# Causal masking of the first attention moved from a mask product on TensorE to a selection on GpSimd

**Profiler page.** How to read it: one execution, slowest core, us unless ns; L and a number is a source line. 1 busy time by engine, 2 the same in 40 slices (tenths; PEclk the granted TensorE clock), 3 DMA queues, 4 the chain that set the end, 5 groups by cost and what they waited for, 6 DMA issues and landing times.

```text
span 413.4 us, 9678 instructions
## 1 busy us (share of the span) xinstructions
PE 318.2 (77%) x3010; PEld 192.7 (47%) x3010; DVE 307.9 (74%) x838; ACT 264.4 (64%) x501; POOL 230.9 (56%) x449
## 2 busy tenths in 40 slices
PE   0047366497799899999999999999787578566883
PEld 0024244264465465665655665665443234234453
DVE  6432362759899687889997978897885574999983
ACT  2124153355577488789777876777465347988993
POOL 6257465838585557769656676235424113566534
PEclk9996796888899899999999999999996789999999
DMA  3675774976655738658757577623413400001111
GB/s 101 203 210 131 223 212 105 271 204 168 169 152 172 219 86 237 187 167 225 201 159 212 147 209 193 166 57 92 108 57 94 90 2 1 2 17 36 39 52 63
DMA packets 73137, 56.20 MB, mean 136 GB/s; under 512 B 5376, under 2 KB 62592, under 8 KB 73088
## 3 DMA queue, kind: packets, MB, share of 16 engines
q1 hardware_dynamic: 68896, 50.87, 44.8%
q10 hardware_dynamic: 4192, 4.73, 4.5%
HBM read 36.45 MB, written 18.87 MB: 134 GB/s over the span
## 4 chain that ended last, share of the span: by engine, by line
PE 45%; DMA 16%; DVE 12%; issue 9%; ACT 8%; SPq 6%; POOL 3%; ACTq 0%; POOLq 0%; DVEq 0%
DMA q<-max_t 8%; PE ps_u L1186 6%; PE ps_st L1155 6%; PE ps_s L1140 5%; DMA k<-k_parts 5%; PE ps_ff L1256 4%; PE ps_st L1122 3%; PE ps_st L1126 3%; PE ps_u L1169 3%; DVE max L1801 3%; PE ps_s L1104 2%; PE ps_t L1284 2%; PE ps_s L1108 2%; SPq L616 2%; DMA k_parts<-k_split 2%
## 5 line engine op out<-in xcount | busy, mean ns | idle before, releaser
L1801 DVE TENSOR_REDUCE max<-ps_s 128x2 f32<-128x512 f32 (+1 forms) x192 | 127.1, 685 | 49.0 <-PE ps_s L1108 28.0
L1507 ACT ACTIVATE p<-ps_st 128x512 f32<-128x512 f32 x128 | 71.9, 596 | 23.6 <-PE ps_st L1155 15.6
L1497 ACT ACTIVATE p<-ps_st 128x512 f32<-128x512 f32 x64 | 37.2, 597 | 30.3 <-PE ps_st L1126 29.9
L1140 PE MATMUL ps_s<-k,q 96*128 96x256 bf16 x256 | 51.2, 284 | 5.6 <-DMA k<-k_parts 3.2
L1155 PE MATMUL ps_st<-q,k 98*128 98x256 bf16 x256 | 48.0, 288 | 4.9 <-ACT p L1507 3.1
L1186 PE MATMUL ps_u<-p,v 128*32 128x256 f32 x512 | 39.5, 422 | 3.4 <-POOL v L874 3.4
L1122 PE MATMUL ps_st<-mask_k,ident_bf 128*128 128x512 bf16 x64 | 26.9, 421 | 18.3 <-DMA q<-max_t 17.5
L1155 PEld LDWEIGHTS ps_st<-q,k 98*128 98x128 bf16 x256 | 21.8, 102 | 20.9 <-issue 6.4
L1140 PEld LDWEIGHTS ps_s<-k,q 96*128 96x128 bf16 x256 | 20.3, 100 | 22.8 <-issue 10.9
L923 POOL TENSOR_SCALAR var<-mv 128x1 f32<-128x1 f32 x32 | 7.3, 229 | 41.8 <-DVE mv L1890 34.1
L1284 PE MATMUL ps_t<-ident_bf,q_split 128*128 128x128 bf16 x128 | 12.8, 259 | 21.6 <-POOL q_split L897 21.6
(11 more groups left out here) (147 smaller groups left out, 798.3 us busy)
## 6 DMA issues: line engine op xcount, KB each, us to landing
k_parts<-k_split SPq DMA_DIRECT2D x16, 512.0 KB, 4.1
q<-q_parts SPq DMA_DIRECT2D x32, 256.0 KB, 3.8
k<-k_parts SPq DMA_DIRECT2D x32, 256.0 KB, 3.6
kv_in<-in_kv SPq DMA_DIRECT2D x16, 256.0 KB, 3.7
q_parts<-q_t SPq DMA_DIRECT2D x16, 256.0 KB, 3.7
q<-q_parts SPq DMA_DIRECT2D x32, 128.0 KB, 3.9
k<-k_parts SPq DMA_DIRECT2D x32, 128.0 KB, 3.6
q_parts<-q_split SPq DMA_DIRECT2D x16, 256.0 KB, 2.8
```

The lines of the kernel that those rows point to most:

```text
L1140: last = pe.matmul(out_[:, f * D:(f + 1) * D], q1[0:STK, odd, h * D + f * P:h * D + (f + 1) * P], k1[0:STK, odd, h * D:(h + 1) * D], start ...
L1497: act.activation(p0[:, g, :], ps_st[bank_of(ST_BANKS, f"s0t{g}")][:, :], ACT.Exp, scale=SCALE).then_inc(exp0_done[g], 1)
L1507: act.activation(p1[:, h, :], ps_st[bank_of(ST_BANKS, f"s1t{h}")][:, :], ACT.Exp, scale=SCALE).then_inc(exp1_done[h], 1)
L1801: dve.tensor_reduce(out_, src, AX.X, ALU.max, negate=True).then_inc(done, 1)
```

**Timings so far.**

| | before |
|---|---|
| time, median of 3 runs (lowest to highest) | 412.84 us (410.18 to 413.76) |
| profiled execution: its own time, its span | 415.81 us, 413.4 us |
| TensorE products busy | 318.2 us, 77% |
| VectorE busy | 307.9 us, 74% |
| ScalarE busy | 264.4 us, 64% |
| GpSimd busy | 230.9 us, 56% |
| chain that ended last, by engine | PE 45%, DMA 16%, DVE 12%, issue 9%, ACT 8%, SPq 6%, POOL 3% |

**Computes.**

```python
def _L0_xattn_ref(query, key, value):          # query: layernorm(x); key, value: ctx_2048
    ...                                        # 16 heads, one chunk of 128 keys
    scores = jnp.einsum('bhqd,bhkd->bhqk', q, kj) * SCALE
    causal = j0 + k_off > q_idx
    scores = jnp.where(causal[None, None], -jnp.inf, scores)
    ...                                        # softmax over the keys, product with the values

x = x + _L0_xattn_ref(_layernorm(x, axis=-1), ctx_2048, ctx_2048)
x = x + _L0_ffn_ref(_layernorm(x, axis=-1), ...)               # dense layer and top-2 LoRA experts
x = x + _L1_xattn_ref(_layernorm(x, axis=-1), ctx_2048, ctx_2048, L1_xattn_gamma)  # 8 heads, no mask
x = x + _L1_ffn_ref(_layernorm(x, axis=-1), ...)               # quantised MLP, 256 to 1024 to 256
return x
```

**Modification.**

`mask_k` and its product in `scores0_t` go. A new step `mask0` on GpSimd sets the exponentials above the diagonal to zero in place, group by group, and `pv0` waits for it instead of for the exponential. The query-major scores keep their mask product. The first `body` below is GpSimd's list, the second ScalarE's; the change of the wait between them is in `pv0`. The orders of steps in all lists of all engines, some stage offsets of the MLP and the orders of groups are changed as well.

```diff
+MASK0 = (4, 4, 4, 4)
...
+MASK0_UNITS = MASK0, ((1, 2, 0, 3), (1, 2, 0, 3), (1, 2, 0, 3))
...
-        mask_k = sb("mask_k", [P, G, P], BF16)
...
-            step.done(pool.affine_select(out=mask_k[:, :, :], in_=mask_k[:, :, :], compare_op=ALU.is_ge, fill=MASKED, base=0,
-                               pattern=[[0, G], [1, P]], channel_multiplier=-1))
...
+            def mask0(t, g):
+
+                b = at(t, MASK0[g])
+                if b is None:
+                    return
+                pool.wait_ge(exp0_done[g], b + 1)
+                kept = p0[:, g, :].rearrange("p (j q) -> p j q", j=G)
+                pool.affine_select(out=kept, in_=kept, compare_op=ALU.is_ge, fill=0.0, base=0, pattern=[[0, G], [1, P]],
+                                   channel_multiplier=-1).then_inc(masked0, 1)
...
             def body(t, odd):
                 q1_mid(t)
+                k_rest_(t, odd)
                 q1_low(t)
-                place_v0(t, odd)
-                k_rest_(t, odd)
-                place_v1(t, odd)
                 k_mid(t)
+                mask0(t, 1)
+                place_v0(t, odd)
+                mask0(t, 2)
                 rstd1_(t)
                 k_low(t)
+                mask0(t, 0)
+                mask0(t, 3)
                 q0_rest(t)
+                place_v1(t, odd)
+                rstd2_(t)
                 q0_mid(t)
-                rstd2_(t)
                 x1b_(t)
...
                 out_ = ps_st[bank_of(ST_BANKS, f"s0t{g}")]
-                pe.matmul(out_[:, :], ident_bf[:, :], mask_k[:, :, :].rearrange("p g k -> p (g k)"), start=True,
-                          stop=False, skip_group_check=True)
                 for j in range(G):
                     c = (g * G + j) * P
-                    last = pe.matmul(out_[:, j * P:(j + 1) * P], k0[0:STM, odd, c:c + P], q0[0:STM, odd, c:c + P], start=False,
-                                     stop=(j == G - 1), skip_group_check=True)
+                    last = pe.matmul(out_[:, j * P:(j + 1) * P], k0[0:STM, odd, c:c + P], q0[0:STM, odd, c:c + P], start=(j == 0),
+                                     stop=True, skip_group_check=True)
...
-                pe.wait_ge(exp0_done[g], b + 1)
+                pe.wait_ge(masked0, b * 4 + in_turn(MASK0_UNITS, b).index(g) + 1)
...
             def body(t, odd):
...
                 copy_gated(t)
-                norm0(t)
                 exp0(t, 1)
                 exp0(t, 2)
+                copy_q0(t)
                 exp1(t, 3)
+                exp1(t, 2)
                 norm0_high(t)
-                copy_q0(t)
-                exp1(t, 2)
                 exp0(t, 0)
+                exp0(t, 3)
                 norm1(t)
                 copy_max1(t)
-                exp0(t, 3)
+                norm0(t)
                 copy_xh1(t)
```

More of the change, by code:

```diff
@@ L150 @@
 S0T_UNITS = S0T, ((1, 2, 0, 3), (1, 2, 0, 3), (1, 2, 0, 3))
-S1T_UNITS = S1T, ((1, 4, 0, 3, 2, 5, 7, 6), (1, 6, 4, 0, 3, 2, 7, 5), (1, 6, 4, 0, 3, 2, 7, 5))
-PV0_UNITS = PV0, ((1, 3, 2, 0), (1, 2, 3, 0), (1, 2, 0, 3))
-PV1_UNITS = PV1, ((3, 1, 2, 0), (1, 0, 3, 2), (1, 0, 3, 2))
+S1T_UNITS = S1T, ((4, 2, 3, 0, 6, 5, 1, 7), (1, 6, 4, 0, 3, 2, 7, 5), (1, 6, 4, 0, 3, 2, 7, 5))
+PV0_UNITS = PV0, ((2, 1, 0, 3), (1, 2, 0, 3), (1, 2, 0, 3))
+PV1_UNITS = PV1, ((1, 0, 2, 3), (0, 1, 2, 3), (0, 1, 3, 2))
 MAX0_UNITS = MAX0, ((2, 3, 0, 1), (2, 3, 0, 1), (3, 2, 1, 0))
 MAX1_UNITS = MAX1, ((6, 5, 2, 0, 1, 3, 7, 4), (5, 6, 2, 0, 1, 3, 7, 4), (5, 6, 2, 0, 1, 3, 7, 4))
-EXP1_UNITS = EXP1, ((1, 5, 4, 6, 2, 0, 3, 7), (7, 5, 1, 6, 4, 0, 3, 2), (7, 5, 1, 6, 4, 0, 3, 2))
+EXP1_UNITS = EXP1, ((2, 0, 7, 1, 4, 5, 3, 6), (7, 5, 1, 6, 4, 0, 3, 2), (7, 5, 1, 6, 4, 0, 3, 2))
+MASK0_UNITS = MASK0, ((1, 2, 0, 3), (1, 2, 0, 3), (1, 2, 0, 3))
 S_BANKS = (("s1_6", S1[6]), ("s1_2", S1[2]), ("s1_0", S1[0]), ("s1_1", S1[1]), ("s1_3", S1[3]), ("s1_7", S1[7]), ("s1_4", S1[4]), ("s0_2", S0[2]), ("s0_3", S0[3]), ("s0_0", S0[0]), ("s0_1", S0[1]), ("s1_5", S1[5]))
@@ L165 @@
 MV3 = 16
-RMS = 17
-XN = 17
+RMS = 18
+XN = 16
 AMAX_IN = 18
@@ L170 @@
 SCALE_IN = 18
-DEQUANT_IN = 20
+DEQUANT_IN = 19
 ROUND_IN = 20
-QUANT_IN = 20
+QUANT_IN = 21
 TURN_IN = 23
@@ L179 @@
 SCALE_HID = 25
-DEQUANT_HID = 27
+DEQUANT_HID = 28
 ROUND_HID = 27
@@ L185 @@
 DOWN = 28
-SCALE_OUTPUT = 30
-ADD_OUTPUT = 29
+SCALE_OUTPUT = 29
+ADD_OUTPUT = 30
 GELU = (26, 25)
@@ L200 @@
 W_BATCH = 9 - FF
-WARM_ZEROED, MASKS_ZEROED, V0_ONES, K0_ONES, V1_ONES, K1_ONES = 1, 5, 6, 7, 8, 9
-CONSTS = 9
+WARM_ZEROED, MASKS_ZEROED, V0_ONES, K0_ONES, V1_ONES, K1_ONES = 1, 4, 5, 6, 7, 8
+CONSTS = 8
 X_GROUPS = ((0, 1), (1, 2), (2, 4), (4, 6), (6, 10), (10, NB))
@@ L458, in program @@
         exp0_done = [sem(f"exp0_done{g}") for g in range(H0 // G)]
+        masked0 = sem("masked0")
         pv0_done = sem("pv0_done")
@@ L747, in fill @@
             def fill(t, odd):
+                load_kv(t, odd)
                 rows1(t, odd)
-                load_kv(t, odd)
                 store_k(t)
@@ L756, in fill @@
                 load_k1(t, odd)
+                store_q0(t)
                 load_q1(t, odd)
-                store_q0(t)
             def body(t, odd):
@@ L765, in body @@
                 rows0(t, odd)
-                load_v1(t, odd)
                 load_k0(t, odd)
                 store_q1(t)
+                load_v1(t, odd)
                 load_k1(t, odd)
@@ L773, in drain @@
             def drain(t, odd):
+                store_k(t)
+                rows1(t, odd)
+                load_k0(t, odd)
+                rows0(t, odd)
+                store_q0(t)
+                store_q1(t)
                 load_kv(t, odd)
-                store_q0(t)
-                rows1(t, odd)
+                load_q0(t, odd)
+                load_k1(t, odd)
+                load_q1(t, odd)
                 load_v1(t, odd)
[L778 to L784, removed]
                 store_out(t)
@@ L1000, in body @@
                 k_low(t)
+                if t == 5:
+                    rstd0_group(4)
+                mask0(t, 1)
+                mask0(t, 2)
                 q0_rest(t)
+                mask0(t, 0)
+                mask0(t, 3)
+                rstd2_(t)
                 q0_mid(t)
+                place_v1(t, odd)
+                x1b_(t)
+                if t == 2:
+                    rstd0_group(2)
+                k_high(t, odd)
+                q0_low(t)
+                q1_rest(t)
+                if t == 1:
+                    rstd0_group(1)
+            def body(t, odd):
+                q1_mid(t)
+                k_rest_(t, odd)
+                q1_low(t)
+                k_mid(t)
+                mask0(t, 1)
+                place_v0(t, odd)
+                mask0(t, 2)
+                rstd1_(t)
+                k_low(t)
+                mask0(t, 0)
+                mask0(t, 3)
+                q0_rest(t)
+                place_v1(t, odd)
                 rstd2_(t)
+                q0_mid(t)
                 x1b_(t)
+                q0_low(t)
                 if isinstance(t, int) and t == 8:
                     rstd0_group(5)
-                q0_low(t)
                 q1_rest(t)
@@ L1065, in drain @@
                 k_rest_(t, odd)
-                place_v0(t, odd)
                 q1_mid(t)
-                dequant_in(t)
                 q1_low(t)
                 k_mid(t)
+                mask0(t, 1)
+                k_low(t)
                 rstd1_(t)
-                q0_rest(t)
-                x1b_(t)
+                mask0(t, 2)
+                dequant_hid(t)
+                place_v0(t, odd)
+                mask0(t, 0)
+                mask0(t, 3)
                 keep_amax_in(t)
-                dequant_hid(t)
                 place_v1(t, odd)
-                k_low(t)
                 rstd2_(t)
                 keep_amax_hid(t)
+                q0_rest(t)
                 q0_mid(t)
+                rms_(t)
+                add_output(t)
+                x1b_(t)
+                q0_low(t)
                 k_high(t, odd)
-                rms_(t)
                 q1_rest(t)
-                add_output(t)
-                q0_low(t)
+                dequant_in(t)
             rstd0_group(0)
@@ L1298, in fill @@
             def fill(t, odd):
-                pv1(t, 1, 1)
-                pv1(t, 0, 1)
+                scores1_t(t, odd, 4)
                 scores1(t, odd, 6)
                 turn_u0(t)
-                scores1_t(t, odd, 1)
                 scores1(t, odd, 0)
                 scores1(t, odd, 2)
-                scores1_t(t, odd, 4)
+                scores0_t(t, odd, 1)
                 turn_gated(t)
-                scores0_t(t, odd, 1)
+                scores1_t(t, odd, 2)
                 scores1(t, odd, 1)
-                pv1(t, 1, 0)
-                scores1_t(t, odd, 0)
+                pv1(t, 0, 1)
                 scores0_t(t, odd, 2)
+                scores1_t(t, odd, 3)
                 scores1(t, odd, 3)
+                pv1(t, 0, 0)
                 turn_q0(t)
```

(188 more changed lines are left out.)

20 lines of the change are left out of this document (removed).

**Outcome.** Faster: a run takes 1.2% less time than it did.

| | after | before |
|---|---|---|
| time, median of 4 runs (lowest to highest) | 407.19 us (406.64 to 409.72) | 412.97 us (410.18 to 413.76) |
| profiled execution: its own time, its span | 406.64 us, 404.8 us | 415.81 us, 413.4 us |

The ratio, an estimate from all executions, is 0.9878 with a 95% interval of 0.983 to 0.9925: 1.2% faster. The two medians are 5.8 us apart. The two spans differ by 8.6 us, but the profiled execution of before took 2.8 us more than its median and that of after 0.5 us less, so about 3 us of the 8.6 belong to these executions.

The account below looks back on a forecast made before the run. TensorE was taken to bound the full-overlap stretch. Removed products lower its floor some 10%, with VectorE then longest; about half, 4.5% over some 150 us, saves 7 us: 406 us predicted, range 399 to 417.

Parts of the forecast that it names:

- TensorE is the fullest engine at full overlap: From 160 to 260 us, TensorE was taken as busy 48.6 and 49.0 of 50 us, ahead of VectorE and GpSimd.
- That it alone sets the pace there: Where all stages overlap, TensorE was said to bound the kernel, being full for some 150 us.
- Each product is worth 380 ns, 4.6 us in 50: At full overlap, 12 removed mask products in 50 us were to free 4.6 of TensorE's 48.6 us.
- the floor: Lowest time of the full-overlap stretch, set by its longest engine; claimed to fall some 10%, not more.
- A selection takes 0.64 us: Each of 64 added GpSimd selections was priced at 0.64 us, 7.7 us in 50, bringing GpSimd to about 43.5.
- VectorE becomes the longest, and about half of the freed time is kept: At full overlap VectorE, unchanged at 45.2 us, leads; about half the 10% counts, 4.5% over 150 us: 7 us.
- The gain is won in the full stretch, and filling and draining feel only the orders: Gain of 7 us placed where TensorE is full; before about 110 and after about 310 us only orders matter.
- The other side, that a GpSimd late in its queue makes the others wait, 419 us: GpSimd delivers key splits and reciprocal deviations late, transfers and normalisations wait: 419 us; slower by over 1% had 0.18.

**Why the prediction was right, and where its sum was off.**

The main cause first: TensorE no longer does the 64 mask products. With those products alone taken out and all orders left as they were, and nothing masking instead, the kernel took 406.8 us beside 411.8 (ratio 0.986), a gain like that of the change (0.988). In the new orders the selections that replace them cost nothing measurable, and the new orders save nothing by themselves: with them and the old product the kernel took 419.1 us beside 411.8. So the forecast named the right cause; where on the span the time is saved is not where it put it, and the nearness of 406 to 407.2 us is in part luck, as the steps below show.

*TensorE is the fullest engine at full overlap: right. That it alone sets the pace there: not borne out.* From 155 to 200 us it is busy 44.9 of 45 us before. A piece of that stretch in the chain of waits before (start us, us, what) is TensorE without a gap:

```profile
189.42 1.51 PE ps_ff L1256 x4
190.94 0.16 PE ps_t L1230
191.10 0.33 PE ps_s L1140 x2
191.42 0.60 PE ps_u L1186 x8
192.02 0.54 PE ps_st L1155 x4
```

Yet with a twentieth of this work gone the batches do not follow each other faster there; the table below has the times.

*Each product is worth 380 ns, 4.6 us in 50: a mis-sized term.* 380 ns is the length of the record. Records on TensorE overlap, and the next product starts 0.22 us after a mask product, so three batches free 2.6 us in 50, not 4.6, and all 64 free 14 us. TensorE's busy time from 155 to 200 us before, and from 147 to 192 us after (about the same three batches, 45 us each), went from 44.9 to 42.6 us, 2.3 less and near the 2.6. The forecast hardly hangs on it: with 2.6 TensorE would keep 46.0 of 50 us and stay above VectorE's 45.2, the floor would be 8% lower instead of 10%, and half of that over 150 us is 6 us instead of 7. The Trainium skill, "TensorE: Matmul & The Clock Gate", section "Back-to-back issue gap", gives about 216 ns for 512 columns at the higher clock as the isolated gap; the 0.22 us here agrees. The 131 ns which that section gives for a sustained stream is not what this stream shows.

*A selection takes 0.64 us: right.* It measured 638 ns, in f32 and in place.

*VectorE becomes the longest, and about half of the freed time is kept: the share was a guess that came near.* The forecast was 4.5%, about half of 10%, over 150 us: 7 us. Measured are 5.8 of the 14 us freed, about two fifths. VectorE is the busiest from 160 to 210 us (47.7 against TensorE's 47.4) and not from 210 to 260 us (43.1 against 45.3). TensorE's mask products are no longer what limits the gain: with the other 64 mask products left out too (the row maxima then taken over all keys), the kernel took 408.9 us beside 415.1, ratio 0.984, no further gain that the intervals resolve. It isn't the selections either, since without any masking of the transposed scores the changed kernel took 408.3 us beside 411.8, ratio 0.985. And the share is not a constant: in the new orders, from the old product to none, the kernel went from 419.1 to 408.3 us, so there 10.8 of the 14 us were kept. A piece of the chain of the changed kernel at full overlap runs through VectorE's list of maxima, residual sums and norms:

```profile
157.63 0.41 DVE xs L2041
158.04 0.60 DVE max L1821
158.64 0.38 DVE x L1893
159.02 0.06 DVE max L1821
159.08 0.46 issue
159.54 0.41 DVE stats L1901
```

That VectorE's list is what now sets the pace was read from this chain and from its 47.7 of 50 busy us; no run made VectorE's work shorter, so it is argued, not shown.

*The gain is won in the full stretch, and filling and draining feel only the orders: not borne out by the traces.* Start of the residual sum of the first attention, by batch counted from 0 (VectorE timeline of each kernel; one execution each):

| us at batch | 0 | 3 | 6 | 9 | 13 | end of span |
|---|---|---|---|---|---|---|
| before | 45.0 | 96.5 | 150.9 | 197.5 | 261.8 | 413.4 |
| after | 43.9 | 94.9 | 143.1 | 190.0 | 254.9 | 404.8 |
| old orders, no mask product, no selection | 43.9 | 93.3 | 143.0 | 189.9 | 252.3 | 403.1 |
| new orders, mask product | 45.9 | 96.4 | 146.8 | 194.4 | 261.6 | 416.3 |
| new orders, no mask product, no selection | 44.3 | 95.6 | 145.0 | 191.4 | 258.1 | 408.7 |

From batch 6 to 13, the full stretch (151 to 262 us before), before takes 111 us and after 112. The 28 products of these seven batches held 6 us of TensorE's queue, at 0.22 us each; taking them out alone gives 1.7 us there in the old orders (111.0 to 109.3) and 1.7 in the new ones (114.8 to 113.2). So, by these single executions, something besides TensorE holds the batches to nearly the same pace; what, no run shows.

After has most of its lead by batch 6 (7.8 of 8.6 us), and 1.1 us of it by batch 0, while the pipeline fills. There a mask product stood between the DMA of the row maxima and the first exponential, and at a granted clock of 0.50 (33.9 to 38.4 us) it held back the next product by 0.38 us:

```profile
33.90 0.58 PE L1122 MATMUL ps_st<-mask_k,ident_bf 128*128 128x512 bf16 x1 [3.79 <-DMA q<-max_t]
34.28 0.63 PE L1126 MATMUL ps_st<-q,k 98*128 98x128 bf16 x4
```

The sum had put the products of this part at nothing. From batch 3 to 6 before takes 18.1 us a batch and after 16.1, but part of that is this one execution of before. From 140 to 145 us its granted clock was 0.66, so partly at the lower of the two levels (1.2 and 2.4 GHz), and TensorE had idled 1.56 us in it for the mean of the weights. The stretch, and from the timeline the product that waited, both before:

```profile
140.00:145.00 5.00, 3.85 (x14) 1.56 (x15) 1.72 (x8) 0.62 (x2) 0.99 (x2) 0.66 0.65 193
```
```profile
141.15 2.98 PE L1256 MATMUL ps_ff<-wff_sb,xh_t 128*128 128x392 f32 x4 [1.56 <-DVE w_mean L2048]
```

The same four products took 1.51 us at 189.42. How the 5.8 us between the medians divide over the span, single traces don't settle.

*The other side, that a GpSimd late in its queue makes the others wait, 419 us: avoided by the orders, and underrated.* With the selections put into the old orders the kernel took 481.9 us beside 411.8, and TensorE waited 66.5 us for them. With only the first attention's own steps moved (group 3 behind group 0, the selections ahead of the query split, the products with the values later) it took 424.0 us beside 415.1, waiting 18.2 us; with all the orders of the change 407.2, waiting 1.5 us. So what the orders do is to make the selection free. Which of the remaining moves matter was not tried, nor why the same orders with the product are 1.5% slower than the old ones.

**What to carry to other kernels.**

Price a removed operation of a pipelined engine by the distance from its start to the next start, not by its record, and count only up to the point where the next bound takes over. Work moved to an engine with idle time is free only if it is placed in that engine's in-order list where its input is there and its consumer isn't yet waiting: the same 40 us of selections cost nothing or 70 us, by their place. When an operation moves between engines, time the orders and the operation apart: here the orders alone lose 1.5%, and removing the product wins 1.4% in the old orders and 3.0% in the new ones, so the two don't simply add. And an engine that is busy nearly all the time need not set the pace alone: compare the time a batch takes in that stretch, before and after, before you credit the gain to it.

**What the runs showed of the hardware.**

GpSimd's selection over 128x512 takes the same time in f32 (638 ns) as in bf16 (635 ns). TensorE's busy share is no measure of its room: at a granted clock of 1.00 a product with 512 columns is recorded with 0.38 us and holds back the next one by 0.22, and the four products with 128 columns behind it, recorded together with 0.39 us, hold back the next one by 0.22 us as well. At a granted clock of 0.50 the 512-column product is recorded with 0.58 to 0.63 us and holds back the next one by 0.38 to 0.43.
